# Finer waits at the group boundaries of a fused feed-forward stage, and another order of its accumulation banks

**Trace summary.** The page is one execution under the profiler, slowest core; times in us unless marked ns, Lnnn a source line. Parts: engine busy times, 40 slices in busy tenths (PEclk is TensorE's granted clock), DMA queues, the critical chain, the costliest instruction groups (busy, mean ns, idle before and its releaser), DMA issues.

```text
span 1477.9 us, 15933 instructions; the slowest of 8 cores (1475.9 to 1477.9 us)
## 1 busy us (share of the span) xinstructions
PE 1401.7 (95%) x6442; PEld 634.4 (43%) x6442; DVE 608.9 (41%) x901; ACT 145.8 (10%) x190; POOL 166.8 (11%) x168
## 2 busy tenths in 40 slices
PE   1688999999999999999999999999999999999998
PEld 1333444444444444444444444444444444444443
DVE  7777323452155222552245222553245322552134
ACT  1372100000100010001000100000100010001000
POOL 9200110010000110011000100011000110011000
PEclk9999999999999999999999999999999999999999
DMA  8910441164221931255320841246320841236113
GB/s 254 205 24 0 86 84 31 29 138 91 57 57 19 181 60 37 48 114 114 57 57 1 176 81 29 57 90 128 69 57 0 172 86 29 58 65 135 29 71 157
DMA packets 31911, 119.47 MB, mean 81 GB/s; under 512 B 2864, under 2 KB 2912, under 8 KB 31840
## 3 DMA queue, kind: packets, MB, share of 16 engines
q0 software_dynamic: 27360, 101.68, 34.9%
q1 hardware_dynamic: 4480, 16.78, 3.1%
HBM read 60.00 MB, written 8.39 MB: 46 GB/s over the span
## 4 chain that ended last, share of the span: by engine, by line
PE 94%; DVE 4%; issue 1%; DMA 1%; ACT 0%; DVEq 0%; POOL 0%; ACTq 0%; POOLq 0%
PE bank L356 30%; PE bank L342 29%; PE bank L346 29%; DVE q_sb L430 2%; PE bank L321 1%; PE bank L325 1%; DMA q_sb<-wbs_d 1%; PE bank L302 1%; PE bank L259 1%; PE bank L304 1%; PE bank L262 1%; PE bank L306 1%; PE bank L268 0%; DVE h_sb L527 0%; PE bank L291 0%
## 5 line engine op out<-in xcount | busy, mean ns | idle before, releaser
L342 PE MATMUL bank<-xln,wgbuf 128*128 128x512 bf16 x1984 | 448.4, 379 | 10.3 <-DVE x_sb L538 8.5
L356 PE MATMUL bank<-h_sb,wd_grp 128*128 128x512 bf16 x2048 | 443.3, 379 | 8.6 <-DVE h_sb L527 8.6
L346 PE MATMUL bank<-xln,wubuf 128*128 128x512 bf16 x1984 | 448.5, 379 | 0.0
L527 DVE SCALAR_TENSOR_TENSOR h_sb<-bank,us_sb,sg_sb 128x512 bf16<-128x512 f32 x128 | 95.9, 751 | 605.6 <-PE bank L346 592.7
L356 PEld LDWEIGHTS bank<-h_sb,wd_grp 128*128 128x128 bf16 x2048 | 199.7, 98 | 252.2 <-issue 12.3
L342 PEld LDWEIGHTS bank<-xln,wgbuf 128*128 128x128 bf16 x1984 | 193.5, 98 | 246.3 <-issue 14.0
L346 PEld LDWEIGHTS bank<-xln,wubuf 128*128 128x128 bf16 x1984 | 194.0, 98 | 234.2
L538 DVE SCALAR_TENSOR_TENSOR x_sb<-bank,ds_sb,x_sb 128x512 f32<-128x512 f32 x256 | 191.0, 751 | 226.7 <-PE bank L356 226.7
L408 ACT ACTIVATE sg_sb<-bank,gs_sb 128x512 f32<-128x512 f32 x128 | 87.8, 687 | 1173.1 <-PE bank L342 1170.0
L224 POOL DMA_DIRECT2D wgbuf<-wg_d x60 | 51.7, 862 | 869.2 <-DVEq L511 869.2
L510 DVE TENSOR_TENSOR wubuf<-negc 128x1024 bf16<-128x1024 bf16 x120 | 77.2, 686 | 0.0
(11 more groups left out here) (79 smaller groups left out, 318.4 us busy)
## 6 DMA issues: line engine op xcount, KB each, us to landing
wgbuf<-wg_d POOLq DMA_DIRECT2D x64, 512.0 KB, 5.2
wubuf<-wu_d POOLq DMA_DIRECT2D x64, 512.0 KB, 7.3
wd_grp<-wd_d POOLq DMA_DIRECT2D x16, 2048.0 KB, 21.9
x_sb<-u_in SPq DMA_DIRECT2D x8, 1024.0 KB, 21.9
out_d<-x_sb SPq DMA_DIRECT2D x16, 512.0 KB, 2.7
wbr_f<-wbr_d POOLq DMA_DIRECT2D x1, 512.0 KB, 11.4
t3w<-wcm_d POOLq DMA_DIRECT2D x1, 256.0 KB, 12.8
q_sb<-wbs_d POOLq DMA_DIRECT2D x1, 64.0 KB, 9.0
```

Of the source, the lines that this page charges most:

```text
L342: mm = t.matmul(GB[i % 4], gate_w(m, k), xlnk(k, lo, hi), start=(k == 0), stop=(k == KC - 1))
L346: mm = t.matmul(UB[i % 4], up_w(m, k), xlnk(k, lo, hi), start=(k == 0), stop=(k == KC - 1))
L356: mm = t.matmul(DB[sl % 4], wd_grp[:, ml * D + c * 128:ml * D + (c + 1) * 128], h_sb[:, ml * T + hh * H:ml * T + (hh + 1) * H], start=(ml ...
L527: v.scalar_tensor_tensor(h_sb[:, ml * T + hh * H:ml * T + (hh + 1) * H], UB[i % 4], us_sb[:, m:m + 1], sg_sb[:, (i % 2) * H:(i % 2 + 1) * ...
```

**Starting point.**

- time, median of three runs: 1479.5 us
- time of the profiled execution: 1479.48 us
- its span, slowest core (all: 1475.9 to 1477.9): 1477.9 us
- TensorE matmul busy: 1401.7 us, 95%
- VectorE busy: 608.9 us, 41%
- ScalarE busy: 145.8 us, 10%
- granted TensorE clock, every core: 0.995
- gate matmuls (L342), 1984: busy 448.4 us, idle before 10.3 us
- up matmuls (L346), 1984: busy 448.5 us, idle before 0.0 us
- down matmuls (L356), 2048: busy 443.3 us, idle before 8.6 us
- chain that ended last: PE 94%, DVE 4%, issue 1%, DMA 1%

**Reference program.**

```python
# x: (1, 8192, 2048)
n = layernorm(x)
s = butterfly(n @ W_b_rank @ W_b_state, A_factors)      # rank 64, state 256, 8 levels of 2x2
x = x + (s @ W_c_rank @ W_c_model + D_vec * n)

n = layernorm(x)
Wg = (gate_w - 128) * gate_scale[:, None]               # (8192, 2048), values 0..255
Wu = (up_w   - 128) * up_scale[:, None]                 # (8192, 2048)
Wd = (down_w - 128) * down_scale[:, None]               # (2048, 8192)
h = silu(n @ Wg.T) * (n @ Wu.T)
x = x + h @ Wd.T
```

**Patch.** The four down banks are taken in the gate banks' order instead of starting with the third. A group's first gate matmuls wait for the adds one bank at a time: half-block i of 0 to 3 waits until the last add that read its bank is done. Half-block 0 runs its up matmuls ahead of its gate matmuls. The first down slot starts when 14 of the group's 16 tiles of h are there; in the first two slots the last matmul, the one that reads block 7, waits for the 15th and the 16th tile.

```diff
@@ -95,7 +95,7 @@
     UB = (bank[2][:, 0:H], bank[2][:, H:T], bank[3][:, 0:H], bank[3][:, H:T])
-    DB = (GB[2], GB[3], GB[0], GB[1])
+    DB = GB
@@ -327,8 +327,6 @@
             for gr in range(NG):
-                if gr > 0:
-                    t.wait_ge(acc_done, 32 * gr)
                 for i in range(4 if gr == 0 else 0, 2 * GS):
                     ml, hh = i // 2, i % 2
                     m = gr * GS + ml
@@ -338,21 +336,35 @@
-                    for k in range(KC):
-                        mm = t.matmul(GB[i % 4], gate_w(m, k), xlnk(k, lo, hi),
-                                      start=(k == 0), stop=(k == KC - 1))
-                    mm.then_inc(gate_mm, 1)
-                    for k in range(KC):
-                        mm = t.matmul(UB[i % 4], up_w(m, k), xlnk(k, lo, hi),
-                                      start=(k == 0), stop=(k == KC - 1))
-                    mm.then_inc(up_mm, 1)
+                    def gate():
+                        if gr > 0 and i < 4:
+                            t.wait_ge(acc_done, 32 * gr - 3 + i)
+                        for k in range(KC):
+                            mm = t.matmul(GB[i % 4], gate_w(m, k), xlnk(k, lo, hi),
+                                          start=(k == 0), stop=(k == KC - 1))
+                        mm.then_inc(gate_mm, 1)
+
+                    def up():
+                        for k in range(KC):
+                            mm = t.matmul(UB[i % 4], up_w(m, k), xlnk(k, lo, hi),
+                                          start=(k == 0), stop=(k == KC - 1))
+                        mm.then_inc(up_mm, 1)
+
+                    if i == 0:
+                        up()
+                        gate()
+                    else:
+                        gate()
+                        up()
                 t.wait_ge(wd_in, 32 * (gr + 1))
-                t.wait_ge(h_done, 2 * GS * (gr + 1))
+                t.wait_ge(h_done, 2 * GS * gr + 14)
                 for sl in range(2 * KC):
                     c, hh = sl // 2, sl % 2
                     if sl >= 4:
                         t.wait_ge(acc_done, 32 * gr + sl - 3)
                     for ml in range(GS):
+                        if sl < 2 and ml == GS - 1:
+                            t.wait_ge(h_done, 2 * GS * gr + 2 * GS - 1 + sl)
                         mm = t.matmul(DB[sl % 4],
```

**Effect.** Change in run time: -1.3%.

The changed kernel takes 1460.9 us (median; 1459.8 to 1461.1) against 1479.5 us: 18.6 us less, a ratio of 0.9872 with a 95% interval of 0.9849 to 0.9894.

What follows compares the result with a forecast made beforehand. TensorE was taken to bound the feed-forward, stopping only at group boundaries; 9.6 us of group starts plus 9.9 us of down starts made 19.5 us, so 1479.5 - 19.5 = 1460.0 us, predicted between 1457 and 1464.

Steps and rivals of the forecast that it cites:

- the stops lie on the path that sets the end: Feed-forward groups: nothing else stops TensorE once they run, so its waits for h and x, 8.6 and 8.5 us, set the end.
- a stop costs more than its idle time: At group boundaries: matmuls overlap, starting 0.216 us apart while one takes 0.38 us, so stops count from start to start.
- 7 x 1.37 = 9.6 us for the group starts: Last down matmul to next group's first gate matmul: 1.59 us, 1.37 us over a regular step, at 7 boundaries, all removed.
- 8 x 1.24 = 9.9 us for the down starts: Step from up to down: first down matmul 1.24 us late, at 8 boundaries, all removed.
- everything late finishes under other work: At both boundaries: the 16th tile of h is wanted 3.2 us on; lagging adds finish under 3.45 us of up matmuls.
- the 16 early up matmuls: At a group's start: 16 up matmuls, 3.45 us, run first and cover the adds that still lag.
- The way to the other side: Whole kernel: TensorE without pauses granted 0.97 clock instead of 0.995, adding about 38 us, giving 1498 us; slower by over 0.2%: 0.03.

**Why the prediction was right.**

The main cause, shown by the runs: TensorE was the bound engine, and it stood still at 15 boundaries, the 8 steps from up to down and the 7 from down to the next group, because a wait for the very last product of VectorE was placed ahead of work that didn't need that product. The change gives it ready work to do at each, and the stops vanish whole. The kernel went from 1479.5 to 1460.9 us, and the loop over the groups, from its first up matmul to its last down matmul, from 1314.3 to 1294.8 us. With the down starts alone relaxed it took 1470.4 us, with the group starts alone 1470.6 us, where the kernel before beside them took 1479.8.

- *That the stops lie on the path that sets the end.* Right. In the stretch that holds the groups TensorE's idle time fell from 20.8 to 3.7 us, and the loop became 19.5 us shorter. No other engine or transfer took over: the waits of TensorE show no new line.
- *That a stop costs more than its idle time.* Right, and it mattered for the size. The idle times sum to 17.1 us (8.6 on h, 8.5 on the adds); measuring from matmul start to matmul start gave 19.5 us, and 19.5 us is what the loop lost. A matmul takes 0.38 us but the next one starts after 0.216, so a stop also loses the overlap. In the trace TensorE's busy time fell too, by 1.9 us in a stretch that held two matmuls more. The Trainium skill, in "TensorE: Matmul & The Clock Gate", section "Step-by-step: what each phase is for", describes this: the drain of one matmul overlaps the fill of the next, so that a stream pays only for its columns, with 215.7 ns measured at 512 columns. The trace agrees: 3.45 us for 16, 0.216 us each.
- *The two terms, 7 x 1.37 = 9.6 us for the group starts and 8 x 1.24 = 9.9 us for the down starts.* Right in mechanism and in size. They were read from the last group alone, but every boundary is alike: in the trace of the kernel before the seven group starts take 1.59 to 1.60 us from matmul start to matmul start and the eight down starts 1.45, and in the changed kernel's all 15 take 0.216. Within the loop the group starts alone were worth 9.7 us, the down starts alone 9.8 and both 19.5. The times of the whole kernels moved by less: by 9.2 and 9.4 us for the parts, and for both by 18.6 us in the first comparison and 19.4 us, with gate ahead of up, in the later one. Between the two profiled executions of the first comparison that rest lies outside the loop: 0.5 us ahead of it and 0.4 us beyond the span. No edit touches what stands ahead of the loop, and its first up matmul started anywhere from 159.0 to 159.9 us in the six profiled executions; why is not known.
- *That everything late finishes under other work.* Right, with slack. The last tile of h was ready at 1400.73 us in the changed kernel's trace; the first matmul that reads it comes 15 steps after 1399.64, at 1402.88. At the last group's start the last add ended at 1290.16, and the first gate matmul came 16 steps after 1289.14, at 1292.59.
- *What the prediction didn't say: which piece of the change is needed.* It credited the group start to the 16 early up matmuls. They are enough, but not needed: with half-block 0's gate matmuls first, as before the change, and the waits by bank the kernel took 1460.4 us, since the first bank's last add had ended 4.2 us before. Nor are the bank order and the single-bank waits needed: with the old order, one wait for all adds behind the early up matmuls and a wait for all of h at the second down slot it took 1460.3 us. The pieces are substitutes. What counts, as far as these runs go, is that ready work longer than the stop stands between the boundary and the wait; the shortest piece that was tried is one down slot of 1.73 us.
- *The way to the other side, a lower clock once TensorE has no pauses.* It didn't happen, and the 0.97 with which the prediction priced it was read from no row: the granted clock of the stretch is 1.00 of the 2.4 GHz level before and after, and 0.994 or 0.995 as the mean of each core in the changed kernel, against 0.995.

That these waits go by bank, and not by address, accords with the Trainium skill, "PSUM — Partial Sum Buffer", section "PSUM bank collisions raise a hardware error": accesses by two engines at once to one bank, within the same 32 partitions, are an error and not a delay, and semaphores are to guard banks. No run here shows a collision, since every kernel starts to write a bank only after its reader is done.

**What to carry to other kernels.**

Where the bound engine crosses from one stage to the next, look at which of its next instructions needs the last product, and put the wait there and not at the stage's head; in these runs ready work longer than the stop, whether an early half-block (3.45 us) or a single slot (1.73 us), hid it whole, and one such piece per boundary was enough. Size a stop from instruction start to instruction start, less one regular step: here that gave 1.24 and 1.37 us where the idle column said 1.07 and 1.22. Small stops add up when they repeat: 15 of them were 1.3% of this kernel.

**What the runs showed of the hardware.**

Two things, both small. Waits that are already met cost nothing visible while TensorE has matmuls in hand: the changed kernel has more of them, one of them ahead of the last matmul of an accumulation, and its matmuls still step at 0.216 us across the boundaries. And the stops were not equally slow to end. In the trace of the kernel before, the timeline at the last group's start, at its down start, and at the one gate start in the first group that waits for a tile of h shows:

```profile
1305.81 0.75 DVE L538 SCALAR_TENSOR_TENSOR x_sb<-bank,ds_sb,x_sb 128x512 f32<-128x512 f32 x1 [0.98 <-PE bank L356]
...
1417.76 0.75 DVE L527 SCALAR_TENSOR_TENSOR h_sb<-bank,us_sb,sg_sb 128x512 bf16<-128x512 f32 x1 [6.16 <-PE bank L346]
```

```profile
154.85 0.75 DVE L527 SCALAR_TENSOR_TENSOR h_sb<-bank,us_sb,sg_sb 128x512 bf16<-128x512 f32 x1 [10.76 <-ACT sg_sb L408]
...
155.96 0.38 PE L342 MATMUL bank<-xln,wgbuf 128*128 128x512 bf16 x1 [1.77 <-DVE h_sb L527]
```

TensorE's first matmul came 0.36 us after the end of that add (1306.56 to 1306.92), but 0.15 us after the end of that tile of h (1418.51 to 1418.66). The kind of product is not what makes the difference: a tile of h by the same instruction, L527, was followed after 0.36 us where a gate matmul waited for it (155.60 to 155.96). In the program two more waits, for the gate and the up weights, stand between the awaited one and the matmul at both gate starts, and none at the down start. So a wait that is already met seems to take some 0.1 us when it stands behind one that has stopped TensorE, an estimate from 0.36 - 0.15 = 0.21 us for two. No run moved these waits alone, so the cause is not shown. If it holds, putting them ahead of the wait for the adds would by itself have saved the kernel before about 7 x 0.21 = 1.5 us.
